# Stage 7 of an eight-stage kernel: TensorE issues the products of probabilities and values one batch later

## Chip, cores, metric

One core of one Trainium2 chip. The metric is the device time of one execution of the whole kernel in microseconds, of which the change touches one stage out of eight. Engines: TensorE (PE; its weight loads are PEld), VectorE (DVE), ScalarE (ACT), GpSimd (POOL), and SyncE (SP), which issues transfers here.

## The reference

Four layers, each a gated cross-attention and a gated feed-forward, on x of 128 x 64 x 128 (batch, tokens, features) with a context of the same shape. The change lies in the cross-attention of the last layer, here "stage 7":

```python
qp = q @ Wq + bq          # q = layernorm(x); k = v = the context
kp = k @ Wk + bk
vp = v @ Wv + bv
qh, kh, vh = ...          # 16 heads of 8 features each
scores = einsum('bhqd,bhkd->bhqk', qh, kh)
attn = softmax(scores, axis=2)          # over the queries
out = einsum('bhqk,bhkd->bhqd', attn, vh)
x = x + tanh(g_xattn[3]) * (out @ Wo + bo)
```

## The kernel before

The residual x stays on chip. Stage 7 takes 8192 tokens in chunks of 512 (8 batches of 64 tokens), two chunks at a time: u = 0, 1 are the two halves of a step, and there are 8 steps (STEPS). Each engine has a program of its own, written out by hand; an engine runs its instructions in order, and the programs meet only in semaphores. Nothing plans the order: it is the order of the lines.

A step begins with mha_inputs (line 972): keys, values and, after the layer norm's transposes, queries. VectorE adds the bias to the values (line 2185), spreads them into padded tiles vpad (line 1130) and cuts the queries by head pairs (line 997). Then come the 8 batches b = 0 to 7 (NB). For each batch, and for each half u:

- scores(b), line 2098: one f32 matmul (counted as two) of 128 x 512 into one of three PSUM banks, score_banks3[u][b % 3].
- row maxima of it on VectorE (line 2179), negated, into shiftb.
- shift(b), line 2105: a bf16 matmul that adds the negated maxima to the scores in the bank.
- the exponential on ScalarE (line 2153), from the bank to prob[u][b % 3], which also leaves the bank free.
- row sums (line 1137) and reciprocals (line 1140) on VectorE.
- GpSimd multiplies the batch's padded values with the reciprocals (line 2168), semaphore "vs".
- values_of_heads, line 1004: 16 small matmul instructions a half that multiply probabilities and scaled values into bank 2 of the half, P[u][2]. These are "the products".

TensorE's order in batch b is scores(b+2), shift(b+1), products(b). VectorE's order is row sums and reciprocals of b, in the first two batches the padding of one half's later values, then row maxima of b+2; after row maxima 5 come the statistics of the next step's layer norm (lines 307, 312), after row maxima 7 its shift (line 355). ScalarE does the layer norm's logarithm and exponential (lines 321, 323) behind exponential 4, and its eight normalisations (line 362) behind exponential 6, so ahead of exponential 7.

The scores of batch b+2 go into the bank of batch b-1. No wait of their own protects that bank: products(b-1), which stand just ahead in TensorE's order, wait for "vs" of b-1, and this comes after exponential b-1.

After the last batch ScalarE copies the products (line 1065), TensorE multiplies them with the output weights (line 1059, token_result), and VectorE adds the result to x (line 1071). Stage 8 begins with a load of constants that waits for the end of stage 7.

Of the kernel before, what the change touches and what calls it, by code (L numbers as in the profile page):

```python
# [15 lines left out]
B, S, D = 128, 64, 128  # L16
CH = 512
NCH = B * S // CH
NB = CH // S
# [5 lines left out]
UU = (0, 1)  # L25
# [99 lines left out]
def build(nc, a, out, at):  # L125
    ctx = ExitStack()
    with ctx:
# [21 lines left out]
        def sems(stage, before=0, past=0):  # L149
            return Sems(stage, before, past)  # L150
# [66 lines left out]
        class Flight:  # L217
# [10 lines left out]
            def V(self, i, u):  # L228

                return self.depth * i + u + 1  # L230
# [159 lines left out]
        def after(eng, stage):  # L390

            if stage is not None:
                eng.wait_ge(ln["done"], stage.before + NCH + 4)
# [501 lines left out]
        prob = [[z[u].take(512) for _ in range(3)] for u in UU]  # L895
# [53 lines left out]
        def n_batch(s, i, b, u):  # L949

            return s.past + 2 * (NB * i + b) + u + 1
# [20 lines left out]
        def mha_inputs(pe, s, ld, i, w, twice, per_chunk, past):  # L972


            for u in UU:
                pe.wait_ge(ld[u], past + per_chunk * i + per_chunk)
                pe.wait_ge(s["att"], s.past + V(i, u))
                pe.matmul(P[u][2][:], w[:, 1, :], cT[u], start=True, stop=True).then_inc(s["k"], 1)
            for u in UU:
                pe.wait_ge(s["twice"], s.past + V(i, u))  # L980
                project_v(pe, w, twice, u, range(4)).then_inc(s["v"], 1)
            ln_turn(pe, s, i, two)
            for u in UU:
                pe.wait_ge(ln["xn"], N(s, i, u))
                pe.matmul(P[u][1][:], w[:, 0, :], xn[u], start=True, stop=True).then_inc(s["q"], 1)
            for u in UU:
                project_v(pe, w, twice, u, range(4, NB)).then_inc(s["v"], 1)

        def half_values(s, i, half, u):

            return 2 * s.past + 4 * i + 2 * half + u + 1
# [8 lines left out]
        def values_of_heads(pe, u, b, probs):  # L1000

            for c in range(4):
                for r in (0, 1):
                    last = pe.matmul(P[u][2][32 * c:32 * c + 32, b * S:(b + 1) * S], vpad[u][:, b, c, r, :], probs(c, r),  # L1004
                                     start=(r == 0), stop=(r == 1), skip_group_check=True)
            return last
# [50 lines left out]
        def token_result(pe, w, u):  # L1057
            for t in range(NT):
                last = pe.matmul(P[u][1][:, t * 128:(t + 1) * 128], att[u][:, t * 128:(t + 1) * 128], w[:, 3, :], start=True, stop=True)  # L1059
            return last  # L1060
# [1011 lines left out]
        v6 = sems("l3x")  # L2072
# [3 lines left out]
        b6 = sems("mha_batch", past=2 * NB * STEPS)  # L2076
# [7 lines left out]
        def l3x_pe(pe):  # L2084
            after(pe, s5)
            for i in range(0, STEPS):
                def scores(b):

                    for u in UU:
                        if b == 2:  # L2090
                            pe.wait_ge(v6["vb"], half_values(v6, i, 1, u))
                        if b == 0:
                            pe.wait_ge(v6["vb"], half_values(v6, i, 0, u))
                            pe.wait_ge(s6["par"], s6.past + V(i, u))
                            pe.wait_ge(s6["wide%d" % u], s6.past // 2 + i + 1)
                            if u == 1:
                                pe.wait_ge(v6["wide1"], i + 1)
                        pe.matmul(score_banks3[u][b % 3][:], par[u][:, b, :, :], wide[u][:, :, b * S:(b + 1) * S],  # L2098
                                  start=True, stop=True).then_inc(b6["s"], 1)

                def shift(b):

                    for u in UU:
                        pe.wait_ge(b6["nmax"], n_batch(b6, i, b, u))
                        pe.matmul(score_banks3[u][b % 3][:], eyeb[:], shiftb[u][:, b % 3, :].unsqueeze(2).to_broadcast([128, HP, S]),  # L2105
                                  start=False, stop=True, skip_group_check=True).then_inc(b6["sub"], 1)

                mha_inputs(pe, s6, ld6, i, w3, twice3, 16, PAST6)
                scores(0)
                scores(1)  # L2110
                shift(0)
                for b in range(NB):

                    if b + 2 < NB:
                        scores(b + 2)
                    if b + 1 < NB:
                        shift(b + 1)
                    for u in UU:
                        pe.wait_ge(v6["vs"], n_batch(v6, i, b, u))
                        values_of_heads(pe, u, b, lambda c, r: prob[u][b % 3][:, (2 * c + r) * S:(2 * c + r + 1) * S])\  # L2120
                            .then_inc(b6["o"], 1)
                for u in UU:
                    pe.wait_ge(s6["att"], s6.past + 2 + V(i, u))
                    token_result(pe, w3, u).then_inc(s6["y"], 1)
# [463 lines left out]
        @block.tensor  # L2588
        def _(pe):
            for program in (l0x_pe, l0f_pe, l1x_pe, l1f_pe, l2x_pe, l2f_pe, l3x_pe, l3f_pe)[:NSTAGE]:  # L2590
                program(pe)
# [42 lines left out]
```

## Time and profile before

| | us |
|---|---|
| runs of the kernel, median (lowest to highest of 3) | 2916.71 (2912.3 to 2921.58) |
| the profiled execution, its own time | 2914.47 |
| its span in the profile | 2912.3 |
| TensorE busy in the span | 2082.7 (72%) |
| VectorE busy | 1792.9 (62%) |
| ScalarE busy | 1242.0 (43%) |
| GpSimd busy | 1097.7 (38%) |

The busy times are averages over eight stages with different limits. What counts for a change in one stage is the order of waits in that stage. "Idle before" of a group is idle time of its engine just ahead of it, with what ended it; "issue" is time in which the engine waited for nothing that the profile shows.

### The profile page before, as it was taken

How to read it: one execution, taken by the hardware profiler on the slowest of the kernel's cores; microseconds unless marked ns; L12 is line 12 of the kernel's file. 1: busy time of each engine (PE TensorE's matmuls, PEld its weight loads, DVE VectorE, ACT ScalarE, POOL GpSimd, SP SyncE). 2: the span in 40 equal slices, each digit the busy share in tenths (PEclk: the TensorE clock that was granted, in tenths of full speed). 3: DMA queues.
4: the chain of work that ended last, by engine and by line, in shares of the span. 5: the costliest groups of instructions: out<-in, count | busy, mean ns of one | idle time of the engine just before them, and what ended most of it. 6: DMA issues, size and time to landing. Idle time of an engine off the chain costs nothing.

```text
span 2912.3 us, 40882 instructions
## 1 busy us (share of the span) xinstructions
PE 2082.7 (72%) x13566; PEld 1315.9 (45%) x13566; DVE 1792.9 (62%) x4779; ACT 1242.0 (43%) x2464; POOL 1097.7 (38%) x1200
## 2 busy tenths in 40 slices
PE   3569888888862688498989966556777775217993
PEld 2347644454541466244444434445444443214662
DVE  4885477777742344476766667787887876222444
ACT  2546444444432344375767642222544343213441
POOL 7952222332237566311010012222333332774553
PEclk9779999999965899699999987778999997558997
DMA  6419300000011111200010059900000001112335
GB/s 199 126 47 203 54 11 10 10 10 19 1 39 43 38 41 43 82 16 29 1 30 1 1 100 202 175 1 0 23 9 15 8 8 52 53 52 66 82 82 197
DMA packets 222419, 158.67 MB, mean 54 GB/s; under 512 B 31779, under 2 KB 198376, under 8 KB 222211
## 3 DMA queue, kind: packets, MB, share of 16 engines
q1 hardware_dynamic: 190582, 107.94, 18.2%
q0 software_dynamic: 15456, 35.36, 3.6%
q10 hardware_dynamic: 16176, 12.77, 1.4%
q8 instruction: 113, 1.85, 0.3%
q14 instruction: 92, 0.75, 0.1%
HBM read 70.34 MB, written 86.45 MB: 54 GB/s over the span
## 4 chain that ended last, share of the span: by engine, by line
PE 38%; DVE 28%; POOL 12%; ACT 8%; issue 7%; DMA 5%; ACTq 1%; SPq 1%; POOLq 0%; DVEq 0%
DVE arena L1137 4%; PE ps L2360 4%; POOL disp L2316 4%; DVE arena L1130 3%; DVE arena L997 3%; ACT arena L362 2%; POOL arena L1114 2%; PE ps L2098 2%; PE ps L1578 2%; PE ps L1579 2%; PE ps L2380 2%; PE ps L831 2%; DVE stats L307 2%; PE ps L824 2%; PE ps L1059 2%
## 5 line engine op out<-in xcount | busy, mean ns | idle before, releaser
L362 ACT ACTIVATE arena<-x_res,shift,rs 128x128 f32<-128x128 f32 x512 | 202.7, 485 | 198.6 <-DVE shift L355 149.2
L1137 DVE TENSOR_REDUCE arena<-arena 128x8 f32<-128x512 f32 x256 | 162.7, 676 | 93.5 <-ACT arena L1089 73.6
L1114 POOL TENSOR_TENSOR arena<-arena 128x512 f32<-128x512 f32 x64 | 90.8, 1419 | 330.1 <-DVE arena L1140 330.1
L375 PE MATMUL ps<-cst,arena 128*128 128x128 f32 x448 | 81.8, 339 | 149.2 <-ACT arena L362 114.7
L2168 POOL TENSOR_TENSOR arena<-arena 128x256 f32<-128x256 f32 x128 | 82.2, 663 | 255.3 <-DVE arena L1140 255.3
L1622 POOL TENSOR_TENSOR arena<-arena,rsc 128x256 f32<-128x256 f32 x48 | 28.5, 614 | 385.0 <-ACT arena L1663 385.0
L2323 POOL DMA_INDIRECT ydst<-arena x136 | 132.1, 972 | 108.0 <-DVE arena L2542 85.7
L1004 PE MATMUL ps<-arena 128*32 128x64 f32 x4096 | 111.1, 236 | 74.0 <-POOL arena L2168 69.8
L2551 DVE TENSOR_TENSOR arena<-ps,arena 128x512 f32<-128x512 f32 x68 | 47.0, 692 | 179.4 <-ACT arena L2437 179.4
L1893 POOL TENSOR_TENSOR arena<-arena 128x512 f32<-128x512 f32 (+1 forms) x32 | 71.2, 2245 | 224.5 <-DVE arena L1874 224.5
L2316 POOL DMA_INDIRECT disp<-arena x128 | 125.1, 977 | 76.9 <-issue 38.7
L1023 PE MATMUL ps<-arena 128*128 128x512 f32 x256 | 142.1, 638 | 10.0 <-DVE arena L1130 10.0
L1103 ACT ACTIVATE arena<-ps 128x512 f32<-128x512 f32 x128 | 75.6, 596 | 157.1 <-PE ps L1045 157.1
L375 PEld LDWEIGHTS ps<-cst,arena 128*128 128x128 f32 x448 | 66.3, 177 | 165.8 <-issue 128.0
L1004 PEld LDWEIGHTS ps<-arena 128*32 128x32 f32 x4096 | 78.3, 115 | 138.1 <-POOL arena L2168 107.0
L2098 PE MATMUL ps<-arena 128*128 128x512 f32 x256 | 125.7, 613 | 15.0 <-DVE arena L997 14.3
L2153 ACT ACTIVATE arena<-ps 128x512 f32<-128x512 f32 x128 | 69.2, 592 | 149.3 <-PE ps L2105 149.3
L2360 PE MATMUL ps<-arena 128*128 x272 | 129.9, 601 | 1.2 <-ACT arena L2423 0.7
L1045 PE MATMUL ps<-cst,arena 128*128 128x128 f32 x512 | 84.8, 292 | 36.6 <-DVE arena L1114 22.4
L1461 DVE TENSOR_TENSOR arena<-ps,arena 128x128 f32<-128x128 f32 x68 | 19.8, 291 | 146.7 <-PE ps L1308 146.7
L1949 PE MATMUL ps<-cst,arena 128*128 128x128 f32 (+1 forms) x192 | 41.7, 401 | 89.7 <-POOL arena L1893 69.2
L307 DVE BATCH_NORM_STATS2 stats<-x_res 128x6 f32<-128x128 f32 x512 | 104.3, 275 | 0.6
(362 smaller groups left out, 5922.6 us busy)
## 6 DMA issues: line engine op xcount, KB each, us to landing
disp<-blank SPq DMA_DIRECT2D x6, 8450.0 KB, 89.0
arena<-disp SPq DMA_DIRECT2D x204, 65.0 KB, 1.9
arena<-ctxT SPq DMA_DIRECT2D x48, 256.0 KB, 3.0
arena<-in_ctx SPq DMA_DIRECT2D x32, 256.0 KB, 4.6
arena<-ydst SPq DMA_DIRECT2D x32, 256.0 KB, 5.2
arena<-in_upw POOLq DMA_DIRECT2D x9, 512.0 KB, 4.6
arena<-in_dnw POOLq DMA_DIRECT2D x9, 512.0 KB, 4.1
x_res<-in_x SPq DMA_DIRECT2D x16, 256.0 KB
```

Source lines behind the costliest of these rows:

```text
L307: last = dve.bn_stats(stats[:, u, t, :], fl.xs(i, u)[:, t * 128:(t + 1) * 128])
L362: last = act.activation((into or tile_of)(fl, u, t), fl.xs(i, u)[:, t * 128:(t + 1) * 128], ACT.Identity, bias=shift[:, u, t:t + 1], scale ...
L375: last = pe.transpose(fl.turned[u][:, t * 128:(t + 1) * 128], (source or tile_of)(fl, u, t), eye)
L997: last = dve.tensor_scalar(wide[u][:, h, :], ks[u], const("pair")[:, h:h + 1], None, ALU.mult)
L1004: last = pe.matmul(P[u][2][32 * c:32 * c + 32, b * S:(b + 1) * S], vpad[u][:, b, c, r, :], probs(c, r), start=(r == 0), stop=(r == 1), ski ...
L1023: pe.matmul(score_banks[u][b % 2][:], par[u][:, b, :, :], wide[u][:, :, b * S:(b + 1) * S], start=True, stop=False)
L1114: eng.tensor_tensor(p3, p3, reciprocals(u, b).unsqueeze(2).to_broadcast([128, HP, S]), ALU.mult)\
L1137: dve.tensor_reduce(sums(u, b), prob[u][buf].rearrange("p (h k) -> p h k", h=HP), AX, ALU.add).then_inc(bs["sum"], 1)
L2098: pe.matmul(score_banks3[u][b % 3][:], par[u][:, b, :, :], wide[u][:, :, b * S:(b + 1) * S], start=True, stop=True).then_inc(b6["s"], 1)
L2316: pool.indirect_dma_start(disp, bass.IndirectOffsetOnAxis(ap=place[b][c][:, k:k + 1], axis=0), rowbuf[b][c][:, k, :], None, bounds_check=R ...
L2323: pool.indirect_dma_start(ydst, bass.IndirectOffsetOnAxis(ap=xin[g % AHEAD][:, t, 128:129].bitcast(I32), axis=0), yrow[r][:, t, :], None, ...
L2360: last = pe.matmul(gate_bank[g % 2][:, t, :], xT8[g % 3][:, t * 128:(t + 1) * 128], wall[:, bass.ds(where[g, t], 512)], start=True, stop=True)
```

## The change

In stage 7 TensorE's loop over the batches gets one more turn, and in each turn the products are those of the batch before: scores(b+2), shift(b+1), products(b-1). The bank that scores(b) of b >= 3 go into gets a wait of its own, on the exponential of batch b-3. The other engines' programs are unchanged. values_of_heads is the function at line 1000, unchanged.

```diff
                     for u in UU:
                         if b == 2:
                             pe.wait_ge(v6["vb"], half_values(v6, i, 1, u))
+                        if b >= 3:
+                            pe.wait_ge(b6["p"], n_batch(b6, i, b - 3, u))
...
-                for b in range(NB):
+                for b in range(NB + 1):
 
                     if b + 2 < NB:
                         scores(b + 2)
                     if b + 1 < NB:
                         shift(b + 1)
-                    for u in UU:
-                        pe.wait_ge(v6["vs"], n_batch(v6, i, b, u))
-                        values_of_heads(pe, u, b, lambda c, r: prob[u][b % 3][:, (2 * c + r) * S:(2 * c + r + 1) * S])\
-                            .then_inc(b6["o"], 1)
+                    if b:
+                        for u in UU:
+                            pe.wait_ge(v6["vs"], n_batch(v6, i, b - 1, u))
+                            values_of_heads(pe, u, b - 1, lambda c, r: prob[u][(b - 1) % 3][:, (2 * c + r) * S:(2 * c + r + 1) * S])\
+                                .then_inc(b6["o"], 1)
```

## Rows read from the trace of the kernel before

**Rows 1.** The page, part 1: busy us, share of the span, instructions.

```profile
PE 2082.7 (72%) x13566; PEld 1315.9 (45%) x13566; DVE 1792.9 (62%) x4779; ACT 1242.0 (43%) x2464; POOL 1097.7 (38%) x1200
```

**Rows 2.** Busy time by stretches of 50 us, 2040 to 2440 us: the sum.

```profile
sum 400.00, PE 301.09 PEld 169.02 DVE 314.06 ACT 173.48 POOL 133.86; mean PE 37.64 PEld 21.13 DVE 39.26 ACT 21.68 POOL 16.73
```

**Rows 3.** Groups by line, 2040 to 2440 us: busy, mean ns | idle before, releaser.

```profile
L2179 DVE TENSOR_REDUCE arena<-ps 128x8 bf16<-128x512 f32 x128 | 82.8, 676 | 5.2 <-PE ps L2098 5.0
...
L1004 PE MATMUL ps<-arena 128*32 128x64 f32 x2048 | 57.9, 237 | 72.5 <-POOL arena L2168 69.8
```

**Rows 4.** The chain that ended last, third step: start us, us, what.

```profile
2153.87 1.10 PE ps L2098 x2
...
2163.60 1.19 DVE arena L1137 x2
2164.79 0.24 DVE arena L1140 x2
...
2167.16 1.20 DVE arena L2179 x2
...
2169.54 0.12 DVE arena L1140
...
2169.74 1.20 POOL arena L2168 x2
...
2171.43 1.93 PE ps L2098 x4
...
2174.08 1.55 DVE stats L307 x8
2175.63 0.54 DVE mv L312 x8
...
2181.39 1.09 ACT arena L2153 x2
2182.47 3.06 ACT arena L362 x8
```

**Rows 5.** Timeline, third step, VectorE: start, us, instruction [idle before, releaser].

```profile
2172.53 0.69 DVE L2179 TENSOR_REDUCE arena<-ps 128x8 bf16<-128x512 f32 x1 [0.17 <-PE ps L2098]
...
2181.17 0.69 DVE L2179 TENSOR_REDUCE arena<-ps 128x8 bf16<-128x512 f32 x1 [0.17 <-PE ps L2098]
...
2181.78 0.16 DVE L355 SCALAR_TENSOR_TENSOR shift<-mv,rs 128x8 f32<-128x8 f32 x1
```

**Rows 6.** Timeline, third step, TensorE: scores 2, products 3, scores 6, shift 5.

```profile
2158.14 1.88 PE L2098 MATMUL ps<-arena 128*128 128x512 f32 x4
...
2173.71 0.69 PE L1004 MATMUL ps<-arena 128*32 128x64 f32 x32
...
2174.33 1.98 PE L2098 MATMUL ps<-arena 128*128 128x512 f32 x4
...
2176.15 0.59 PE L2105 MATMUL ps<-arena,eyeb 128*128 128x512 bf16 x2
```

**Rows 7.** Stretches of 2 us: length, TensorE busy, granted clock, DMA, GB/s.

```profile
2136.00:2138.00 2.00, 0.00 (x0) 0.76 0.00 0
...
2142.00:2144.00 2.00, 2.00 (x9) 0.53 0.00 0
...
2152.00:2154.00 2.00, 0.17 (x2) 1.00 0.84 227
```

**Rows 8.** The chain, output matmuls of steps 4 to 6.

```profile
2238.58 3.78 PE ps L1059 x16
...
2288.63 3.00 PE ps L1059 x16
...
2337.59 3.78 PE ps L1059 x16
```

**Rows 9.** The chain, last step: row sums of batches 2 and 7.

```profile
2415.33 1.19 DVE arena L1137 x2
...
2428.68 1.14 DVE arena L1137 x2
```

## Prediction

> **What bounds the kernel now.** I read the page first. No engine fills the whole span: TensorE is busy 72% of it, VectorE 62% [rows 1]. So the question is what sets the pace inside stage 7, which lies between about 2040 and 2440 us and has eight steps. Cutting that into eight stretches of 50 us gives VectorE 314.06 and TensorE 301.09 of 400 us [rows 2]: two engines at three quarters, neither full, so they wait for each other. The grouping by line says where. The products of probabilities and values (line 1004) made TensorE sit idle for 72.5 us, nearly all of it until GpSimd's scaling of the values (line 2168) was done; the row maxima on VectorE (line 2179) lost only 5.2 us to waits [rows 3].
>
> A wait of 72.5 us is not a gain of 72.5 us. The chain that ended last tells what part sets the end [rows 4]. In the first three batches of a step it runs along VectorE without a break (row sums, reciprocals, value padding, row maxima). Batch 2 ends that: from the first reciprocal at 2169.54 the chain leaves VectorE for GpSimd (1.20 us for both halves), passes the 16 matmuls of line 1004 and enters the scores of batch 5 (1.93 us, from 2171.43), and only then comes back to VectorE's row maxima. The same detour comes again before the scores of batch 7. The step's end is a second thing: after the last exponentials that come early (batch 6, from 2181.39) ScalarE does the layer norm of the next step (3.06 us from 2182.47), and the exponential of batch 7 queues behind it. The timeline shows how little VectorE loses in the detours: row maxima of batches 5 and 7 each start after 0.17 us of waiting for the scores, and each for both halves, so four such waits a step (one of each pair is shown) [rows 5].
>
> **The change, part by part.**
>
> *Products one batch later.* TensorE now issues the scores of batch b+2 and the shift of b+1, then the products of b-1. The scores no longer stand behind the wait for GpSimd's scaling of batch b-1, in whose place comes a wait for exponential b-1, which frees the bank. That exponential precedes the row sums, the reciprocals and the scaling, so it is always the earlier event. The number of matmuls is the same: none added, none removed, no DMA moved. Per batch TensorE has 1.98 us of scores, 0.59 of shift and 0.69 of products [rows 6].
>
> Is TensorE then early enough? Row maxima of batch 3 end at 2167.16 + 1.20 = 2168.36 [rows 4]. After it: shift 3 (0.59), products 1 (0.69, their scaling long done), scores 5 (1.98): done at 2171.6. VectorE wants them after row sums and reciprocals of batch 3, at about 2172.4 (it started them at 2172.53 after its 0.17 us [rows 5]). Going on, shift 4 (0.59), products 2 (0.69) and scores 6 (1.98) end at 2174.9, shift 5, products 3 and scores 7 another 3.26 us later, at 2178.1; VectorE wants scores 7 at about 2179.8 (the sum below, up to row maxima 7). So both detours vanish, with 0.8 and 1.7 us to spare, and from batch 2 on VectorE works without a break until the small layer norm shift (line 355).
>
> What that is worth, first way, as a sum of VectorE's work from 2169.54: four pairs of row maxima (4 x 1.20), three pairs of row sums (3 x 1.19), four pairs of reciprocals (4 x 0.24; the first was already begun at 2169.54), the statistics (1.55 + 0.54) and the shift of 0.16 make 11.58 us [rows 4, 5]. So the shift is done at 2181.12. Shift 6 follows maxima 6 (about 2178.3 in the same sum), and the exponentials of batch 6 then end by 2178.3 + 0.59 + 1.09 = 2180.0, before the layer norm can start. The layer norm thus starts right after 2181.12 instead of 2182.47: about 1.3 us. Second way, from the waits: four waits of 0.17 us are 0.68, and VectorE's consecutive instructions overlap by about 0.08 us (the shift begins at 2181.78, while the maximum before it ends at 2181.17 + 0.69 = 2181.86 in the pattern of [rows 5]), lost four times: 1.0 together. Behind the shift's end at 2181.94 ScalarE still did exponentials of batch 6 until 2182.47, another 0.5 us that goes. Together 1.5. I take 1.4 us a step. All after it (layer norm, exponential 7, row sums 7, scaling 7, products 7, output) is one chain and moves with it: products 7 wait for GpSimd before and after alike, so the lag adds nothing there.
>
> *The last step* has no layer norm. There TensorE sets the pace, with the same chain. Row sums of batch 2 start at 2415.33 and those of batch 7 at 2428.68 [rows 9]. VectorE alone needs 1.19 + 4 x (0.24 + 1.20 + 1.19) + 0.24 = 11.95 us for what lies between, which would put the latter at 2427.28: again 1.4 us.
>
> *The wait for the score bank.* 5 batches x 2 halves x 8 steps = 80 waits, each satisfied before TensorE comes to it: between shift b-1, which releases exponential b-1 (1.09 us for both halves [rows 4]), and scores b+2 lie two batches of products, scores b+1 and shift b, at least 3.9 us. The scores of batch 2 already carry a wait for each half and take 1.88 us; those of batch 6, without one, 1.98 [rows 6]. So I cost it at nothing. From above: if each held its weight load back by the 0.17 us of the smallest wait in the timeline, that is 1.7 us a step on TensorE, hidden by the 0.8 to 1.7 us to spare for the most part; 0.5 us a step could show, 4 us in all. Queued behind it are the shift and the products, and only the shift has VectorE's time on it.
>
> *The clock at the step's end.* TensorE's granted clock falls to 1.2 GHz there: in the stretch from 2136 it is granted 0.76 with no matmul running, and it comes back at the end of the stretch from 2142 [rows 7]. It falls where TensorE has only products and a shift to do. The output matmuls of line 1059 then take 3.78 us in one step and 3.00 in the next, and the steps are 50.05 and 48.96 us long in turn [rows 8]. After the change the scores of batch 7 end some 3 us earlier against an end only 1.4 us earlier, so the thin stretch becomes about 1.6 us longer; the fall stays, and I leave the mix of the two kinds as it is. Elsewhere no longer idle stretch arises: the 1.83 us idle in the stretch from 2152 left the clock at full [rows 7]. All steps of the short kind would give 3 x 1.1 = 3.3 us more, all of the long kind take 4 x 1.1 = 4.4.
> A rule of the Trainium skill speaks against the change here (TensorE: Matmul & The Clock Gate, "HAM oscillation — how this bites in real kernels"): waits between bursts of matmuls bring the clock down, and the next burst starts at half rate. The rows of the step's end agree; the row from 2152 shows a pause without a fall. By the rule with every step of the long kind the sum would be 11.2 - 4.4 = 6.8 us; by the rows as they alternate it is 11.2.
>
> *Sum.* 8 x 1.4 = 11.2 us. The profiled execution took 2914.47 us (span 2912.3 and 2.2 around it), so 2903.3; the median of the runs is 2916.71, 2.2 above that execution, and would give 2905.5. I say 2904. About 0.3% (8.7 us) is what a measurement of this kernel can tell from no change, so the forecast is not far beyond it.
>
> **The rivals.**
>
> *Part of it is given back.* Some other wait on VectorE's way (exponentials 4 or 5, or GpSimd at the same memory) leaves 0.3 to 0.9 us a step: 2.4 to 7.2 us, 2907 to 2912. For it: 0.8 us of room at scores 5 is small. Against: every input of VectorE that I followed is early.
>
> *Nothing moves.* VectorE is the engine with most work in the stage (314.06 us [rows 2]), and the change takes none of that away; if its waits were only displaced, the time stays 2914 to 2917. Against it: the chain leaves VectorE twice a step, with TensorE idle meanwhile.
> The Trainium skill (Perfetto Trace Analysis, "Identifying Performance Opportunities") says that improving a kernel generally means improving its most-contended engine; by that rule this change, which does not touch VectorE's work, gives 2914.5.
>
> *Slower, by the clock.* The longer thin stretch keeps the low clock for longer: through the output matmuls and the next step's keys, values and scores. Line 1059 shows what it does: 3.78 us against 3.00 [rows 8]. If the low stretch reached 5.6 us further into matmuls on the chain, half of it, 2.8 us a step, would be lost: 8 x (2.8 - 1.4) = 11 us, 2926. It decides from 2.8 us further on, where the 1.4 us are used up. Against: the stretch after products 7 is dense with matmuls, and the clock came back in it in every step.
>
> *More than forecast.* The clock no longer falls, or all steps are of the short kind: 3 to 10 us more, 2893 to 2900.
>
> **How the numbers follow.** Forecast 0.65, of which 0.57 gain more than 0.3% (2898 to 2906) and 0.08 a little less; more than forecast 0.05; part given back 0.15; nothing 0.08; slower 0.07. Faster by over 0.3%: 0.57 + 0.05 = 0.62. Within: 0.08 + 0.15 + 0.08 = 0.31. Slower: 0.07. The range 2896 to 2917 reaches from all steps of the short kind with 1.5 us each (15.3, and the spread of the runs below it) to nothing at the runs' median. The likeliest case alone has 2899 to 2908.
>
> **What would show it.** Right: row maxima of batches 5 and 7 without a wait before them; layer norm (line 362) some 27.2 us after the step's first scores (2153.87) instead of 28.6 [rows 4]; the idle time of line 1004 until GpSimd down from 69.8 us to that of the products of batches 6 and 7; steps of about 48.1 us on average instead of 49.5. Wrong: if VectorE has a new wait of over half a microsecond before row sums or maxima, or ScalarE before the layer norm, or the granted clock is low beyond the keys.

## The result and the profile after

Twenty executions of each kernel have medians of 2904.21 us (2894.62 to 2915.20) after the change and 2914.01 us (2905.04 to 2922.83) before it. The ratio is 0.9962, with a 95% interval from 0.9949 to 0.9975: 11.1 us faster, between 7.3 and 14.9 (the two medians alone differ by 9.8).

The profiled execution of the changed kernel can't be set against that of before as a whole. It took 2912.21 us, but there the first scores of stage 7 start at 2066.48 us, and before at 2054.82: the stages ahead of stage 7, which the change doesn't touch, were 11.66 us longer in that execution. So the comparison is made inside stage 7, from the first scores to the load of constants that the chain enters behind the last step. In the kernel before that is 2054.82 to 2435.94. The chain of the kernel before, start and length in us:

```profile
2054.82 1.10 PE ps L2098 x2
...
2435.94 3.50 DMA arena<-in_const
```

In the changed kernel it is 2066.48 to 2434.35: 367.87 us instead of 381.12, 13.25 less. The lengths of the seven steps between first scores and first scores were 48.96, 50.09, 48.98, 50.05, 48.96, 50.03 and 48.95 us; they are 48.27, 48.04, 47.92, 47.85, 47.83, 47.80 and 47.79 now, 1.50 less on average. The last step, to the load, went from 35.10 to 32.37. The chain of the changed kernel, with the first step, the second from its batch 2 on, two later steps' output matmuls, and the end of the last:

```profile
2066.48 1.10 PE ps L2100 x2
...
2100.72 3.78 PE ps L1059 x16
...
2114.75 1.10 PE ps L2100 x2
...
2130.43 0.24 DVE arena L1140 x2
2130.66 1.16 DVE arena L2182 x2
2131.82 1.19 DVE arena L1137 x2
...
2133.24 1.15 DVE arena L2182 x2
2134.40 1.55 DVE stats L307 x8
...
2137.89 1.16 DVE arena L2182 x2
...
2140.38 1.24 DVE arena L2182 x2
2141.62 0.09 DVE shift L355
2141.73 3.19 ACT arena L362 x8
...
2148.98 3.57 PE ps L1059 x16
...
2244.95 3.38 PE ps L1059 x16
...
2388.42 3.33 PE ps L1059 x16
...
2416.48 1.19 DVE arena L1137 x2
...
2428.21 1.14 DVE arena L1137 x2
...
2431.41 2.06 PE ps L1059 x16
...
2434.35 3.47 DMA arena<-in_const
```

Against [rows 4] the two detours are gone. From the reciprocals at 2130.43 the chain stays on VectorE, through row maxima 4 to 7, until the layer norm shift. The layer norm (line 362) starts 26.98 us after the step's first scores. Before, the timeline of the third step (first scores at 2153.87) has 28.49:

```profile
2182.36 3.18 ACT L362 ACTIVATE arena<-x_res,shift,rs 128x128 f32<-128x128 f32 x8
```

The groups by line of the changed kernel, 2040 to 2440 us (busy, mean ns | idle before, releaser):

```profile
L2182 DVE TENSOR_REDUCE arena<-ps 128x8 bf16<-128x512 f32 x128 | 80.6, 671 | 0.0
...
L1004 PE MATMUL ps<-arena 128*32 128x64 f32 x2048 | 53.9, 248 | 24.5 <-POOL arena L2171 24.0
L2107 PE MATMUL ps<-arena,eyeb 128*128 128x512 bf16 x128 | 44.9, 393 | 32.6 <-DVE arena L2182 32.5
```

VectorE's row maxima wait for nothing now (5.2 us in [rows 3]). TensorE's idle time in front of the products fell from 72.5 to 24.5 us, but 32.6 us of idle time now stand in front of the shifts, with VectorE's row maxima as the releaser. Before, the matmuls of the shift had none, by the same view:

```profile
L2105 PE MATMUL ps<-arena,eyeb 128*128 128x512 bf16 x128 | 38.1, 380 | 0.0
```

So of the 48.0 us taken from line 1004, 32.6 only changed their name: TensorE waits for the engine that sets the pace. What is left, 15.4 us, is near the gain of 13.25.

The timeline of the changed kernel shows the room of scores 5 and 7, second step:

```profile
2130.24 1.98 PE L2100 MATMUL ps<-arena 128*128 128x512 f32 x4
2133.16 1.24 DVE L2182 TENSOR_REDUCE arena<-ps 128x8 bf16<-128x512 f32 x2
2136.17 1.98 PE L2100 MATMUL ps<-arena 128*128 128x512 f32 x4
2140.38 1.24 DVE L2182 TENSOR_REDUCE arena<-ps 128x8 bf16<-128x512 f32 x2
2141.53 0.16 DVE L355 SCALAR_TENSOR_TENSOR shift<-mv,rs 128x8 f32<-128x8 f32 x1
```

Scores 5 are done at 2132.22, 0.9 us ahead of row maxima 5; scores 7 at 2138.15, 2.2 us ahead of row maxima 7. The clock still falls at the step's end. Stretches of 2 us of the changed kernel, columns as in [rows 7]:

```profile
2146.00:2148.00 2.00, 0.44 (x16) 0.50 0.00 0
...
2152.00:2154.00 2.00, 2.00 (x8) 0.95 0.00 0
```

TensorE is granted 1.2 GHz (0.50) while products 7 run, and full speed is back in the stretch from 2152, behind most of the output matmuls of line 1059 (3.57 us in this step).

### The profile page after: what moved, and what is told of

The parts are those of the page before. It is cut to its first block, busy times and chain, and to the rows that moved or that the text cites. A ratio compares the mean times of both kernels' runs of the same rounds, so it can differ in the third digit from the quotient of the medians.

```text
span 2910.0 us, 40860 instructions
## 1 busy us (share of the span) xinstructions
PE 2093.4 (72%) x13544; PEld 1320.3 (45%) x13566; DVE 1790.4 (62%) x4779; ACT 1245.7 (43%) x2464; POOL 1098.9 (38%) x1200
## 4 chain that ended last, share of the span: by engine, by line
PE 37%; DVE 30%; POOL 11%; ACT 8%; issue 7%; DMA 5%; ACTq 1%; SPq 1%; POOLq 0%; DVEq 0%
DVE arena L1137 5%; PE ps L2363 4%; POOL disp L2319 4%; DVE arena L1130 3%; DVE arena L997 3%; ACT arena L362 2%; POOL arena L1114 2%; PE ps L1578 2%; PE ps L1579 2%; PE ps L2383 2%; PE ps L831 2%; DVE arena L2182 2%; PE ps L824 2%; DVE stats L307 2%; PE ps L1059 2%
```

## The experiments

The theory at this point: TensorE's order put scores 5 and 7 behind products that waited for GpSimd; taking them from behind that wait is the whole gain, and the wait for the score bank costs nothing. Rivals: the gain comes from the extra wait, from the tail of the step, or from the clock. All ratios are against the kernel before, run beside each; "per step" is first scores to first scores in the profiled execution.

**The wait alone.** Old order, with the new wait.

```diff
+                        if b >= 3:
+                            pe.wait_ge(b6["p"], n_batch(b6, i, b - 3, u))
```

> The old order, with the wait for the score bank added alone (80 waits). Theory (the gain comes from the two detours of a step, in which scores 5 and 7 stand behind products 2 and 4 and these behind GpSimd): no change, within 0.1% of before (0 to 3 us), steps of 49.0 to 50.1 us as before. Rival (the wait itself, or what it does to the weight loads, moves the time): 4 us or more either way.

2915.20 us, ratio 0.9995 (0.9983 to 1.0006); stage 7 took 381.31 us against 381.12, with the same alternating steps. The wait costs and gives nothing that can be measured here.

**Only the two products that the chain named.** New wait; products 2 and 4 lag, the others stay where they were.

```diff
+        LAGGED = (2, 4)
...
-                    if b:
+                    for p in [b - 1] * (b - 1 in LAGGED) + [b] * (b < NB and b not in LAGGED):
```

> Only the products of batches 2 and 4 lag (behind scores 5 and 7 and the shifts beside them); the products of the other six batches stay where they were. Theory: these two are the detours, so nearly all of the gain: 8 to 12 us faster than before, first scores to layer norm about 27.0 us. Rival (each lagged batch gives its share): a quarter of it, about 3 us.

2904.66 us, ratio 0.9967 (0.9949 to 0.9985), 9.6 us faster. Its timeline, first scores and layer norm of the second step:

```profile
2103.29 4.00 PE L2101 MATMUL ps<-arena 128*128 128x512 f32 x8 [1.83 <-DVE arena L997]
...
2130.27 3.19 ACT L362 ACTIVATE arena<-x_res,shift,rs 128x128 f32<-128x128 f32 x8 [1.44 <-DVE shift L355]
```

The layer norm comes 26.98 us after the first scores, as with all products lagging. Two moved products of eight give what all eight give.

**All but these two.** The same with

```diff
+        LAGGED = (0, 1, 3, 5, 6, 7)
```

> The complement of the run in which products 2 and 4 lag: all products lag but those of batches 2 and 4, which stay ahead of scores 5 and 7. Theory: both detours stay, so no gain in seven of the steps and at most 1 us in the last one: 0 to 2 us faster. Rival (each lagged batch gives its share): three quarters of the gain, 8 us.

2935.17 us, ratio 1.0064 (1.0044 to 1.0084): 19 us slower, where no change or a small gain was expected. The detours stay: in a step with the clock up, the layer norm comes 28.48 us after the first scores, as before. But in this order products 1 and 2 run one behind the other ahead of scores 5 and, in five of the seven steps, the clock falls at scores 5 and 7. Which pause brings it down is not shown. The timeline in a step with the clock down, scores 5 and 7:

```profile
2230.92 2.94 PE L2101 MATMUL ps<-arena 128*128 128x512 f32 x4
...
2239.66 3.68 PE L2101 MATMUL ps<-arena 128*128 128x512 f32 x4
```

and a stretch of 2 us of the same kernel in the middle of scores 7, columns as in [rows 7]:

```profile
2240.00:2242.00 2.00, 2.00 (x3) 0.50 0.00 0
```

Scores that take 1.98 us at the full clock took 2.94 and 3.68 here, on the chain. These five steps were longer than 51 us.

**A slower GpSimd, in the old and the new order.** If the old order waits for GpSimd and the new one doesn't, a delay of the scaling must show in the old order alone. A product of 128x256 that nothing reads was put ahead of GpSimd's scaling, once for each half: first in batches 0 to 5, then, in a second pair, only in batches 2 to 5 (the form shown).

```diff
+                        if 2 <= b < 6:
+                            pool.wait_ge(extra[u], 4 * i + b - 2)
+                            pool.tensor_tensor(scratch[u], cst[:, 0:256], cst[:, 128:384], ALU.mult).then_inc(extra[u], 1)
```

Batches 0 to 5, old order:

> The old order, with one more GpSimd product of 128x256 (about 0.6 us) ahead of each scaling of batches 0 to 5, so the second half's scaling is done some 1.2 us later. The added product changes no result. Theory: each of the two detours of a step gets about 1.2 us longer, so a step 2.4 us: 17 to 24 us slower in all. Rival (GpSimd is not on the way, the gain came from TensorE's order in some other way): less than 5 us slower.

Batches 0 to 5, new order:

> The new order with the same added GpSimd products. Theory: the lag hides them, since scores 5, 6 and 7 no longer stand behind them: as fast as the new order alone, 9 to 12 us faster than before, so some 30 us apart from the old order with the same addition. Rival (GpSimd not on the way): slower than the new order by as much as the old order was by the same addition.

Old order 2956.99 us, ratio 1.0148 (1.0129 to 1.0167), 43 us slower, twice what was expected. New order 2918.11, ratio 1.0007 (0.9995 to 1.0019): not the 2904 expected, the gain is lost. In batches 0 and 1 VectorE pads values (line 1130, here 1132) while GpSimd does the added product. The group by line of this kernel:

```profile
L1132 DVE TENSOR_TENSOR arena<-arena,cst 128x256 f32<-128x256 f32 x127 | 67.5, 597 | 0.0
```

One padding takes 597 ns on average, where the changed kernel without the addition has 58.1 us for 128, 520 ns by the same view; four of them in a row took 2.86 us instead of 2.22, twice a step, 1.3 us on the chain. In four of the eight steps scores 5 also took 3.18 to 3.21 us instead of 1.98, at a granted 0.50. So in this pair a slower VectorE and the clock came in beside the delay, and the second pair leaves batches 0 and 1 alone. Old order:

> The old order with the added GpSimd product (0.73 us beside the 0.61 of a scaling) only in batches 2 to 5, where VectorE does no padding of values that it could slow down. It changes no result. Theory: the second half's scaling is done 1.3 to 1.45 us later, and both detours of a step grow by that: 2.6 to 2.9 us a step, 20 to 26 us slower than before. Rival (most of the loss with the addition in batches 0 to 5 was VectorE's padding, 0.65 us longer for each of two batches): under 8 us slower.

New order:

> The new order with the same addition in batches 2 to 5. Theory: the products of b-1 come about 2.6 us after their scaling could start, so the addition is hidden: within 3 us of the new order, 8 to 12 us faster than before. Rival (the lag does not hide GpSimd; the 13 us lost with the addition in batches 0 to 5 were its own): still 10 us or more slower than the new order, so not faster than before.

Old order 2954.15 us, ratio 1.0150 (1.0127 to 1.0173): 43.7 us slower. New order 2902.26, ratio 0.9958 (0.9944 to 0.9973): as fast as without the addition, with the layer norm 27.03 us after the first scores. This is the test that decides: the same delay costs 43.7 us in one order and nothing in the other. The timeline of the old order with the delay, row maxima 5, scores 7, row maxima 7 (both halves):

```profile
2183.27 0.69 DVE L2184 TENSOR_REDUCE arena<-ps 128x8 bf16<-128x512 f32 x1 [1.53 <-PE ps L2100]
...
2191.43 3.45 PE L2100 MATMUL ps<-arena 128*128 128x512 f32 x4
...
2193.55 0.69 DVE L2184 TENSOR_REDUCE arena<-ps 128x8 bf16<-128x512 f32 x1 [2.66 <-PE ps L2100]
...
2194.92 0.69 DVE L2184 TENSOR_REDUCE arena<-ps 128x8 bf16<-128x512 f32 x1 [0.69 <-PE ps L2100]
```

and that of the new order with it, one of GpSimd's added products and row maxima 5:

```profile
2165.02 0.73 POOL L2174 TENSOR_TENSOR arena<-cst 128x256 f32<-128x256 f32 x1
...
2166.31 1.24 DVE L2187 TENSOR_REDUCE arena<-ps 128x8 bf16<-128x512 f32 x2
```

In the old order VectorE's wait for scores 5 grew from 0.17 to 1.53 us, about the length of the two added products, as expected. Most of the excess sits at scores 7: they ran at a granted 0.50 and took 3.45 us instead of 1.98, so the waits there became 2.66 and 0.69 us. And line 1059 (here 1061) took 3.78 us at the end of every step but the last. TensorE's longer pause was paid for twice, as a wait and as a slow burst behind it. The Trainium skill says (TensorE: Matmul & The Clock Gate, "HAM oscillation — how this bites in real kernels") that behind a wait that is long enough the next burst starts at half rate. The trace agrees here: TensorE was idle for 2.13 and 0.81 us ahead of the two halves of products 4, and scores 7 behind them had the low clock.

**The step's end.** After the change the layer norm of the next step (line 362, 3.19 us on ScalarE) still stands between row maxima 7 and exponential 7 on the chain. Moved behind the copies of the output, it leaves the chain there. In the new order and in the old:

```diff
-                    if b in (4, 6) and i + 1 < STEPS:
-                        (ln_rstd if b == 4 else ln_norm)(act, s6, i + 1, two)
+                    if b == 4 and i + 1 < STEPS:
+                        ln_rstd(act, s6, i + 1, two)
...
+                if i + 1 < STEPS:
+                    ln_norm(act, s6, i + 1, two)
```

New order:

> The new order, and on ScalarE the next step's layer norm (line 362, 3.19 us) moved from ahead of exponential 7 to behind the copies of the products. Theory (behind the detours the step's end is one chain, in which exponential 7 queues behind the layer norm; VectorE waits 2.31 us there): row sums 7 follow row sums 6 at once, 2.3 to 2.7 us a step less, 16 to 19 us below the new order, and up to 1.5 us a step more if TensorE's clock then no longer falls: 25 to 40 us below before. Rival (the layer norm is then late for the next step's transposes and moves the wait there): less than 8 us below the new order.

Old order:

> The old order of TensorE, with the layer norm of the next step behind the copies of the products on ScalarE, as in the run of the new order with it, which measured 0.9911 of before. Theory: the two detours are there with either place of the layer norm, 1.0 to 1.5 us a step, so this is 8 to 12 us slower than the new order with the same move and 12 to 18 us faster than before. Rival (with exponential 7 no longer queued behind the layer norm the detours are hidden, and the lag's gain is gone): within 4 us of the new order with the same move.

New order 2887.15 us, ratio 0.9911 (0.9892 to 0.9930); old order 2888.33, ratio 0.9898 (0.9874 to 0.9921). Both are some 26 and 30 us faster than the kernel before, and no gain of the lag can be told from noise there, where 8 to 12 us were expected. The timeline of the new order, from row sums 7 to the next first scores:

```profile
2128.69 1.23 DVE L1137 TENSOR_REDUCE arena<-arena 128x8 f32<-128x512 f32 x2
2132.20 2.94 PE L1059 MATMUL ps<-w,arena 128*128 128x128 f32 x16 [0.17 <-ACT arena L1065]
...
2145.36 4.00 PE L2100 MATMUL ps<-arena 128*128 128x512 f32 x8 [1.83 <-DVE arena L997]
```

and of the old order:

```profile
2102.26 4.00 PE L2098 MATMUL ps<-arena 128*128 128x512 f32 x8 [1.72 <-DVE arena L997]
...
2131.83 1.23 DVE L1137 TENSOR_REDUCE arena<-arena 128x8 f32<-128x512 f32 x2
2135.12 2.05 PE L1059 MATMUL ps<-w,arena 128*128 128x128 f32 x16 [0.17 <-ACT arena L1065]
```

In the old order row sums 7 come 29.57 us after the first scores, in the new one 28.28 (from 2100.41): the lag still gives 1.29 us in the steps shown. But from row sums 7 to the next first scores the old order needs 15.56 us (to 2147.39) and the new one 16.67. The output matmuls take 2.05 us in the one and 2.94 in the other: there the clock stays up (granted 1.00 from 2130 to 2138), here it falls (0.50 from 2128 to 2134). Line 1059 stays at 2.05 us or 2.07 in seven of the old order's eight steps and takes 2.93 to 3.78 in seven of the new order's eight. Over seven steps the means are 45.60 us in the old order and 45.48 in the new, so the gain of the order and the loss of the clock nearly cancel.

**The clock held.** To take the clock out of the comparison, filling bf16 matmuls whose results nothing reads were put ahead of products 6 and 7, in the new order (5 and 12 of them) and the old one (7 and 13).

```diff
+                def fill(n):
+
+                    for _ in range(n):
+                        pe.matmul(score_banks3[0][2][:], eyeb[:], shiftb[0][:, 2, :].unsqueeze(2).to_broadcast([128, HP, S]),
+                                  start=True, stop=True)
...
+                    if b >= NB - 1:
+                        fill({NB - 1: 5, NB: 12}[b])
```

New order:

> The new order, with 5 matmuls of 512 bf16 columns ahead of products 6 and 12 ahead of products 7 in each step, into a bank that nobody reads, where TensorE idles (1.06 and 2.79 us). Theory (the low clock at the step's end is what remains there on TensorE's part): the clock stays up, the output matmuls take 1.8 instead of 3.4 us and products 7 0.46 instead of 0.75: 1.6 to 1.9 us a step, 12 to 15 us below the new order. Rival (the filling comes late or in the way): products 7 start later, no gain or a loss.

Old order:

> The old order with the same filling where it idles at the step's end (7 and 13 matmuls, for 1.44 and 2.79 us). Theory: the clock and the order are separate gains, so the old order gains 1.5 to 2.9 us a step, 12 to 20 us, and stays 9 to 14 us slower than the new order with filling. Rival (part of the lag's gain was the clock, with steps of one kind instead of two in turn): less than 5 us between the two.

New order 2899.26 us, ratio 0.9937 (0.9914 to 0.9960); old order 2906.20, ratio 0.9965 (0.9951 to 0.9979). Line 1059 took 2.05 us at the end of every step in both, and five of seven steps of the new order are 46.29 or 46.30 us long, all seven of the old 47.78 to 47.80. The timeline of the new order:

```profile
2247.50 4.00 PE L2100 MATMUL ps<-arena 128*128 128x512 f32 x8 [1.83 <-DVE arena L997]
2281.51 2.05 PE L1059 MATMUL ps<-w,arena 128*128 128x128 f32 x16 [0.17 <-ACT arena L1065]
...
2340.08 5.70 PE L2100 MATMUL ps<-arena 128*128 128x512 f32 x8 [1.83 <-DVE arena L997]
```

and of the old:

```profile
2248.40 4.00 PE L2098 MATMUL ps<-arena 128*128 128x512 f32 x8 [1.83 <-DVE arena L997]
2283.90 2.05 PE L1059 MATMUL ps<-w,arena 128*128 128x128 f32 x16 [0.17 <-ACT arena L1065]
2296.18 4.00 PE L2098 MATMUL ps<-arena 128*128 128x512 f32 x8 [1.83 <-DVE arena L997]
```

With the clock the same in both, the order is worth 47.79 - 46.29 = 1.50 us a step. In whole executions the two are some 8 us apart (9 to 14 were expected). The old order gained some 10 us by the filling, where 12 to 20 were expected, and the new order some 7 below the changed kernel, where 12 to 15 were: two of its steps, of 47.42 and 49.10 us, lost the clock elsewhere. In the longer one the first scores at 2340.08 took 5.70 us instead of 4.00.

**Both put together.** New order; half of the layer norm ahead of the copies of the output and half behind them; 4 filling matmuls ahead of shift 7, 3 ahead of products 6, 1 ahead of products 7. The part of the edit that splits the layer norm; its filling, and the removal of the old place as above, are left out:

```diff
+                if i + 1 < STEPS:
+                    ln_norm(act, s6, i + 1, two, us=(0,))
                 mha_output_act(act, s6, b6, i)
+                if i + 1 < STEPS:
+                    ln_norm(act, s6, i + 1, two, us=(1,))
```

> A version meant to be the fastest: the new order, the layer norm of the next step half ahead of and half behind the copies of the products, and filling matmuls (4 ahead of shift 7, 3 ahead of products 6, 1 ahead of products 7). Theory: the move gives its 15 us below the new order and the clock another 8 to 14: 30 to 42 us below before. Rival (filling delays shift 7, now on the way, or ScalarE's keys come too late): no better than the move alone, 26 us below before.

2877.46 us, ratio 0.9866 (0.9843 to 0.9889): 39 us below the kernel before, the fastest of all that ran. Its timeline:

```profile
2141.98 5.70 PE L2100 MATMUL ps<-arena 128*128 128x512 f32 x8 [1.83 <-DVE arena L997]
2175.24 2.05 PE L1059 MATMUL ps<-w,arena 128*128 128x128 f32 x16 [0.17 <-ACT arena L1065]
```

Steps take 43.85 us with line 1059 at 2.05, but two of seven take 45.54: there, as at 2141.98, the first scores meet the low clock and need 5.70 us.

## Why the prediction came out, and where it missed

*Both detours vanish.* Right. Row maxima of batches 5 and 7 have no wait, the room at scores 5 and 7 is 0.9 and 2.2 us where 0.8 and 1.7 were worked out, and products 2 and 4 alone carry the gain. The delay of GpSimd that costs 43.7 us in the old order and nothing in the new shows that the wait for GpSimd was on the way before and no longer is.

*1.4 us a step.* Measured 1.51 to the layer norm by the timeline (28.49 to 26.98; the chain in [rows 4], which begins line 362 only behind the exponentials, has 28.60), 1.50 in the steps' mean length, 1.50 with the clock held. The first way was the poorer one: its 11.58 us of VectorE work measured 11.26, from the reciprocals at 2130.43 to the end of the shift (2141.53 + 0.16); three of the four row maxima there take 1.15 or 1.16 us, not 1.20, and the shift adds 0.09 to the chain, not 0.16. The second way, from the waits, had 1.5.

*The last step.* The term was 1.4; it measured 2.73. From row sums 2 to row sums 7 it is 11.73 us instead of 13.35, so 1.62, near the term. The other 1.1 is the clock: before it was granted at 0.50 in the stretch of 2 us from 2432, now at 1.00 from 2430 to 2434, and line 1059 took 2.95 us there before and 2.05 now, products 7 some 0.2 us less. The prediction had the fall stay at every step's end, so this part was not foreseen.

*The own wait costs nothing.* Right. The wait alone changes nothing (0.9995), but in the old order, where products stand ahead of it. In the changed kernel the scores take 1.88 or 1.98 us a batch in every step, and only 9 of their 256 weight loads have idle time put down to the exponential, 0.24 us each, which other loads of the same scores have as "issue".

*The clock at the step's end.* The fall stays in seven of eight steps, as said. That the mix of two kinds stays is wrong: all steps have one kind now, and line 1059 drifts from 3.78 to 3.33 us. The mean over seven steps is 3.46 us against 3.35 before, so the error cost 0.1 us a step and can't be seen in the time. The rule weighed there would have made every step of the long kind, 6.8 us in all; the clock does fall in all steps but the last, and only the first has 3.78. Of the rival by the clock nothing came true in the changed kernel. What it feared does exist nearby: another order of the same products, all but 2 and 4 lagging, lost 19 us with the clock down in the middle of the step.

*"Elsewhere no longer idle stretch arises."* It held for this order: no scores took longer than 1.98 us a batch. It was argued from one row and is no general property; with other lags, or with filling, the clock fell at scores 5, at scores 7 or at the first scores. At 2340.08 and at 2141.98 in the filled kernels the idle time just ahead of the first scores was the same 1.83 us as in the row from 2152, and there the scores of two batches took 5.70 us instead of 4.00.

*The rivals.* Nothing moves: refuted, 11 us came without a change in VectorE's work. By the rule weighed there (the Trainium skill, Perfetto Trace Analysis, "Identifying Performance Opportunities") the time would have been 2914.5. The prediction took the rule too narrowly: the same section goes on, under "Optimization Strategy", to the gaps on that engine and to what blocks it there. The waits of VectorE's row maxima, 5.2 us in [rows 3] and 0.0 now, are such gaps. Part given back: not seen. More than forecast: the clock fell in every step but the last, so its condition was not met.

*The time.* That the median after lies within 0.3 us of the forecast is partly luck: the terms measured 13.25 us together (10.52 for seven steps, 2.73 for the last) instead of 11.2, the interval of the difference is 3.8 us to either side, and the twenty runs of the kernel before have a median 2.7 us below the one forecast from.

What stays open: why the clock stays up at nearly every step's end when the layer norm is moved in the old order, and falls in the new. Both traces show the granted clock, neither shows a cause beyond a different pattern of pauses. In the same way the alternation of steps before, and its loss after, was seen and not explained.

## What to carry to other kernels

Where an engine's in-order queue waits for a slow partner, and work with finished inputs stands behind that wait, put this work ahead of it; the chain of waits says which instances matter (here two of eight per step), and the idle time of the group does not (72.5 us idle, 11 us gained). Test such a reason by delaying the partner: the delay must show in the old order and vanish in the new. After any reordering of TensorE's work read its granted clock stage by stage, since a pause that costs nothing itself can make the next burst slow.

## What the runs showed of the hardware

- A pause of TensorE is paid for a second time when the clock falls behind it: the scores of a batch took 1.98 us at the granted full clock, and 2.94 to 3.68 us in steps where it fell to 0.50.
- VectorE's paddings of 128x256 f32 took 597 ns on average with an added GpSimd product of the same shape beside them in two batches, and 520 ns without it. Four in a row took 2.86 us beside GpSimd's scaling and the added products, 2.22 beside the scaling alone; eight in a row with GpSimd idle took 2.76.
- Executions of the changed kernel differ by 20 us (2894.62 to 2915.20), and the longer ones tend to have the lower mean granted clock: 0.862 in the fastest, 0.855 in the slowest.
